# Second recurrence of a four-layer recurrent kernel: gated input, sum and tanh at full width, the leak product on ScalarE

**Profiler page.** The page is one execution under the profiler, slowest core; times in us unless marked ns, Lnnn a source line. Parts: engine busy times, 40 slices in busy tenths (PEclk is TensorE's granted clock), DMA queues, the critical chain, the costliest instruction groups (busy, mean ns, idle before and its releaser), DMA issues.

```text
span 791.8 us, 18600 instructions
## 1 busy us (share of the span) xinstructions
PE 770.0 (97%) x6182; PEld 743.4 (94%) x6182; DVE 639.8 (81%) x1439; ACT 466.0 (59%) x1070; POOL 285.4 (36%) x296
## 2 busy tenths in 40 slices
PE   8999999999999999989999999988999999999996
PEld 8999999999999999878888888977999999999996
DVE  5788888888888887698888888868888888777772
ACT  6344544444444444666777777654676766666664
POOL 3343886555555555300000000025334344344411
PEclk9999999999999999999999999999999999999998
DMA  9955675463333333366777866422445445455543
GB/s 331 319 136 162 175 189 143 126 185 79 80 80 87 81 81 79 102 178 143 192 160 178 210 171 166 116 68 87 93 89 93 107 81 107 93 119 119 119 81 67
DMA packets 119056, 104.41 MB, mean 132 GB/s; under 512 B 72674, under 2 KB 97769, under 8 KB 118882
## 3 DMA queue, kind: packets, MB, share of 16 engines
q1 hardware_dynamic: 107826, 78.19, 36.7%
q0 software_dynamic: 10608, 24.77, 15.4%
q10 hardware_dynamic: 576, 0.92, 0.3%
HBM read 54.30 MB, written 49.68 MB: 131 GB/s over the span
## 4 chain that ended last, share of the span: by engine, by line
PE 88%; DVE 6%; DMA 2%; ACT 2%; issue 1%; POOL 0%; ACTq 0%; DVEq 0%; POOLq 0%; SPq 0%
PE bank L445 35%; PE bank L466 30%; PE bank L602 11%; PE bank L590 10%; PE bank L633 2%; DMA wc<-cmats 1%; DMA ein<-rows 1%; ACT bank L837 1%; DMA yrow<-yrows,slot_i 0%; DVE hsq L1363 0%; DMA rows<-ein,slot_i 0%; DVE wkr L1127 0%; DVE rg L1280 0%; DVE wvr L1127 0%; DMA yrows<-yo 0%
## 5 line engine op out<-in xcount | busy, mean ns | idle before, releaser
L445 PE MATMUL bank<-h,wm 128*128 128x128 f32 x2032 | 248.6, 275 | 0.8 <-ACT h L1005 0.8
L445 PEld LDWEIGHTS bank<-h,wm 128*128 128x128 f32 x2032 | 237.5, 192 | 1.6 <-ACT h L1005 1.1
L466 PE MATMUL bank<-xsp,wr_g 128*128 128x256 f32 x1152 | 166.0, 288 | 0.0
L1588 POOL DMA_INDIRECT yrow<-yrows,slot_i x64 | 73.8, 1154 | 224.3 <-DMA yrows<-yo 200.7
L466 PEld LDWEIGHTS bank<-xsp,wr_g 128*128 128x128 f32 x1152 | 144.0, 189 | 0.0
L602 PEld LDWEIGHTS bank<-wvr,hidr 128*128 128x128 f32 x768 | 94.5, 194 | 6.6 <-issue 6.6
L602 PE MATMUL bank<-wvr,hidr 128*128 128x256 f32 x768 | 96.9, 286 | 3.0 <-DVE hidr L1127 3.0
L590 PE MATMUL bank<-einr,wkr 128*128 128x512 f32 x384 | 93.4, 396 | 1.6 <-DVE einr L1127 1.1
L1539 POOL TENSOR_TENSOR xs<-xs,h 128x256 f32<-128x256 f32 x63 | 46.4, 737 | 128.5 <-DVE h L1297 118.9
L590 PEld LDWEIGHTS bank<-einr,wkr 128*128 128x128 f32 x384 | 70.0, 188 | 20.2 <-ACT hrel L934 5.1
L853 ACT ACTIVATE rg<-bank 128x256 f32<-128x256 f32 x63 | 24.2, 384 | 109.8 <-PE bank L445 109.8
(11 more groups left out here) (143 smaller groups left out, 1264.5 us busy)
## 6 DMA issues: line engine op xcount, KB each, us to landing
rows<-zeros SPq DMA_DIRECT2D x4, 2048.0 KB
wkv<-w_key SPq DMA_DIRECT2D x16, 512.0 KB, 4.5
wkv<-w_value SPq DMA_DIRECT2D x16, 512.0 KB, 5.8
out<-xs SPq DMA_DIRECT2D x31, 256.0 KB, 3.2
out<-h POOLq DMA_DIRECT2D x31, 256.0 KB, 4.2
turned<-quad SPq DMA_DIRECT2D x244, 32.0 KB
ein<-turned SPq DMA_DIRECT2D x61, 128.0 KB
ein<-rows SPq DMA_DIRECT2D x60, 128.0 KB, 5.7
```

The costliest lines, as they stand in the source:

```text
L445: mm = pe.matmul(dst(o), w[:, k, o * P:(o + 1) * P], rhs(k), start=start and o == 0 and k == 0, stop=k == K - 1, skip_group_check=True)
L466: mm = pe.matmul(pair_of(bk)[:, o, :, :], wr_of(m)[:, m % 3, a, k, o * P:(o + 1) * P], rhs(b, k), start=not seeds and (o, k, a, b) == (0, ...
L1588: pool.indirect_dma_start(yrow[:, u, :], None, yrows, bass.IndirectOffsetOnAxis(slot_i[:, t:t + 1], axis=0), bounds_check=zero_row, oob_is ...
```

**Starting point.**

| what | value |
|---|---|
| time, median of three runs (lowest to highest) | 792.88 us (791.55 to 794.63) |
| profiled execution: own time, span | 793.52 us, 791.8 us |
| busy share of the span: PE, PEld, DVE, ACT, POOL | 97%, 94%, 81%, 59%, 36% |
| granted TensorE clock, mean | 0.995 |
| chain that ended last | PE 88%, DVE 6%, DMA 2%, ACT 2% |
| gated input, half a step (VectorE), all steps | 34.0 us in 128, 290 ns each |
| leak times state plus gated input, half a step (VectorE), 540 to 792 us | 38.5 us in 126, 347 ns each |
| sigmoid of the gate, half a step (ScalarE) | 40.1 us in 128, 364 ns each |
| tanh of the second recurrence, half a step (ScalarE), 540 to 792 us | 36.1 us in 126, 310 ns each |
| a 128x256 activation of the first recurrence (ScalarE, line 853) | 384 ns each |
| TensorE's waits that the profile lists, 540 to 792 us | 4.3 us in all: 2.2, 1.1 and 0.2 for a split input (VectorE), 0.8 for the third recurrence's state |

**Reference program.**

```python
def _L2_cond_ref(h_t, z, W, b, alpha):      # the second recurrence, D = 256
    Wh = W[:, :D]
    Wz = W[:, D:]
    leak = 1.0 - alpha
    def step(h, z_t):
        gate = jax.nn.sigmoid(h @ Wh.T + z_t @ Wz.T + b)
        h_new = jnp.tanh(h * leak + gate * z_t)
        return (h_new, h_new)
    _, hs = jax.lax.scan(step, h_t, jnp.swapaxes(z, 0, 1))
    return jnp.swapaxes(hs, 0, 1)
...
x = x + _L0_cond_ref(cond, x, ...)     # gated recurrence
x = x + _L1_cond_ref(x, ids, cond, ...)  # experts
x = x + _L2_cond_ref(cond, x, ...)
x = x + _L3_cond_ref(x, cond, ...)     # h = tanh(h @ Wh + x_t @ Wx + b)
```

**Patch.** Full width on VectorE and in tanh, a product moved to ScalarE.

VectorE's gated input (`gz`) is computed in one operation of 128x256 in place of two of 128x128. The product of the leak and the old state, until now part of VectorE's second operation, becomes a tile of its own (`kept`), made by ScalarE in two halves with a scale for each partition, in ScalarE's list right before the wait for the gate's product. VectorE's sum (`pre`) is one addition of 128x256, and tanh is one operation of 128x256 that releases both halves of the state at once. The two sigmoids stay.

```diff
             def gate2(t, q, s, banks=G):
+                keep(t, s)
                 act.wait_ge(g_mm, t + 1)
                 for k in range(K):
                     act.activation(g2[:, half(k)], pair_of(banks[q])[:, k, s, :], ACT.Sigmoid,
                                    bias=vec[:, V_B2, k:k + 1]).then_inc(g_sig, 1)
 
             def state2(t, s):
+                act.wait_ge(pre_ready, t + 1)
+                act.activation(h2[:, s, :], pre[:, :], ACT.Tanh).then_inc(h2_ready, K)
+
+            def keep(t, s):
+
+                act.wait_ge(leak_ready, 1)
+                act.wait_ge(h2_ready, 2 * t + 2)
                 for k in range(K):
-                    act.wait_ge(pre_ready, 2 * t + k + 1)
-                    act.activation(h2[:, s, half(k)], pre[:, half(k)], ACT.Tanh).then_inc(h2_ready, 1)
+                    a = act.activation(kept[:, half(k)], h2[:, 1 - s, half(k)], ACT.Copy, scale=leak[:, k:k + 1])
+                a.then_inc(kept_ready, 1)
...
             def inner(t, s):
 
-                for k in range(K):
-                    dve.wait_ge(g_sig, 2 * t + k + 1)
-                    dve.tensor_tensor(gz[:, half(k)], g2[:, half(k)], xs[:, bass.ds(t * W + W + k * B, B)], ALU.mult)\
-                       .then_inc(gz_ready, 1)
-                dve.wait_ge(h2_ready, 2 * t + 2)
-                for k in range(K):
-                    dve.wait_ge(gz_ready, 2 * t + k + 1)
-                    dve.scalar_tensor_tensor(pre[:, half(k)], h2[:, 1 - s, half(k)], leak[:, k:k + 1], gz[:, half(k)],
-                                             ALU.mult, ALU.add).then_inc(pre_ready, 1)
+                dve.wait_ge(g_sig, 2 * t + 2)
+                dve.tensor_tensor(gz[:, :], g2[:, :], xs[:, at(t)], ALU.mult).then_inc(gz_ready, 1)
+                dve.wait_ge(kept_ready, t + 1)
+                dve.wait_ge(gz_ready, t + 1)
+                dve.tensor_tensor(pre[:, :], gz[:, :], kept[:, :], ALU.add).then_inc(pre_ready, 1)
```

More of the change, by code:

```diff
@@ L178, in build @@
             g2 = sb("g2", [P, W])
-            gz, pre = sb("gz", [P, W]), sb("pre", [P, W])
+            gz, pre, kept = sb("gz", [P, W]), sb("pre", [P, W]), sb("kept", [P, W])
         x0_in, x1_in, x_in = sem("x0_in"), sem("x1_in"), sem("x_in")
@@ L230, in build @@
         g_mm, g_sig, gz_ready, pre_ready = sem("g_mm"), sem("g_sig"), sem("gz_ready"), sem("pre_ready")
-        wx_in = sem("wx_in")
+        wx_in, kept_ready = sem("wx_in"), sem("kept_ready")
         p3_mm, out_ready, last_stored = sem("p3_mm"), sem("out_ready"), sem("last_stored")
```

**After the run.** Slower: a run takes 1.4% more time than it did.

The changed kernel takes 805.04 us (median of four, 804.12 to 805.08) against 793.60 us for the kernel before in the same measurement: a ratio of 1.0145 (95% interval 1.0121 to 1.0168). It is slower by about 11.5 us, beyond the predicted range.

A forecast was written before the change was run, and what follows sets the result against it. TensorE was taken to set the pace; five or so late steps losing 0.25 us each, and a little more at the start, gave about +1.2 us: 794.0 us, between 791.0 and 798.0.

The forecast's parts named there:

- TensorE sets the pace, so a step costs only what its chain outlasts TensorE's other products.: Second recurrence: TensorE busy all 40.00 us of 40; a step costs only what its gate-to-state chain outlasts TensorE's other products.
- Earlier in the stage the turning of expert rows gives TensorE 0.46 us more per step: Before the stage's end, TensorE's extra 0.46 us per step leaves about 0.2 us spare; only five late steps lose 0.25 each.
- The copy fills an idle gap of 0.21 us, so the sigmoids start 0.36 later.: In ScalarE's list ahead of the sigmoids: a 0.57 us leak-product copy meets 0.21 us idle, delaying the sigmoids 0.36 us.
- the sum: Late-stage chain: 772.62 + 0.57 + 0.63 + 0.86 + 0.4 plus little hand-overs, state at about 775.15, 0.25 us late.
- Hand-overs are little, and the copy takes 0.57 us, as the two tanh of that size do.: In the second recurrence's chain, hand-overs add little; ScalarE's leak-product copy takes 0.57 us, judged by two equal-sized tanh.
- The way to the other side: Hand-overs or ScalarE's fuller list eat 0.2 us spare plus 0.1 in each of some 60 steps: near 799 us; slower 0.21.

**Why the prediction was wrong.**

**The main cause.** The kernel is slower by 1.45% (about 11.5 us) because ScalarE's new copy of leak times state stands in its list ahead of the sigmoids and of the third recurrence's state, where TensorE soon waits for one or the other: in the last stage its weight loads for state products stood still for 9.3 us in place of 1.6, 5.1 of them for the third recurrence's state and 2.5 for the second's. The copy added to the kernel before, alone and read by nobody, cost 0.92% (7.7 us). All of the widening without the copy (the product with the leak left out) cost 0.18% (1.1 us). The two together cost more than their sum (1.10%), which goes with what the traces show. In the late part of the stage full width lengthens the chain from the sigmoids to a usable state from 1.68 to 2.17 us. The next sigmoids then begin 1.25 us after the state in place of 1.74, and in no run do they begin sooner there: nothing is left to take up the copy's delay. With the copy the chain is 0.07 us longer still, since the sum starts 0.10 us after the gated input in place of 0.03; why is open. The excess of some 0.35% is about as large as the uncertainty of the three ratios together; in the late part of the traces it is plain (a pair of steps takes 0.43 us more with the copy alone, 0.01 with the width alone, 0.62 with both).

**TensorE sets the pace, so a step costs only what its chain outlasts TensorE's other products.** Right, and it is why VectorE's 11.4 us of saved work bought nothing. The error was in how long the chain gets, how much room it has, and in taking it for the only chain that TensorE waits for.

**Earlier in the stage the turning of expert rows gives TensorE 0.46 us more per step, so there the longer chain still fits, with about 0.2 to spare, and only five steps or so lose.** This step failed. The row was read at 657 us, where four loads of the turning stand together in every other step and receptance products run in the steps between. From the 34th step on, in the last third of the stage, those products are over and each step has only two of the loads, 0.25 us. So not five steps but nearly all 28 from the 34th to the 62nd lost, 0.3 us each on average: 8.3 of the 10.6 us by which the span grew.

**The copy fills an idle gap of 0.21 us, so the sigmoids start 0.36 later.** This was read from an odd step. There the sigmoids of the changed kernel come 1.25 us after the state, as early as in any run: the copy holds up nothing. In even steps it comes behind a split that itself waits for VectorE's addition, and the sigmoids start 0.46 us after they could. **The third recurrence's state**, next in ScalarE's list after them, was not in the sum at all, and waiting for it is the largest part of TensorE's new idle time (the 5.1 us above); where the copy was added alone, TensorE waited 0.42 us for it in a pair of steps near 740 us. That the place in the list matters was shown by moving the copy: behind the sigmoids it cost as much (804.69 us), while for even steps put ahead of the split, into ScalarE's wait for VectorE, it cost some 5 us less (799.54 us).

**Hand-overs are little, and the copy takes 0.57 us, as the two tanh of that size do.** Both were too small. Between the second sigmoid and the end of tanh lie 1.27 us of work (0.42, 0.43 and 0.42) and 0.34 us of hand-overs; the sum had 0.07. The copy takes 393 ns a half, not tanh's 310, and 0.69 us in all. The Trainium skill, "ScalarE: Activation LUTs", section "What ACT_TABLE_LOAD costs", says that each per-partition pointer operand adds about 93 ns to an activation; the traces agree (83 ns more for the copy, which takes its scale from a tile, than for the tanh of the same size, which takes none).

**The way to the other side** was that hand-overs or ScalarE's fuller list eat the 0.2 us to spare and 0.1 more in each of some 60 steps (799 us). That was the right mechanism with the wrong size: it came to 0.3 us a step in 28 steps and to 1.25 us in all in the 32 before them.

**What fell on the way.** The first theory after the result held the copy for the whole cause and full width for harmless in any form. With the leak product back on VectorE in two halves, and no copy, the kernel took 801.41 us: that chain is about 0.2 us longer than with one wide addition, and as nothing was left to spare, about all of it shows (3.62 us a step, against 3.42). With only the gated input at full width, and sum and tanh released in halves, the late part is at TensorE's pace again, though the kernel took 796.47 us for a loss earlier in the stage. The Trainium skill, "Perfetto Trace Analysis", section "Optimizing Scalar/DVE Operations", advises larger operations where an engine is saturated, and breaking them up where one that isn't makes others wait. The late part of this kernel is of the second kind: VectorE is busy for 30.57 us of 40 there in the kernel before, and ScalarE for 27.43.

**What to carry to other kernels.**

Where another engine sets the pace, an operation moved to a half-idle engine is priced by its place in that engine's list: ask what stands behind it, and whether that is what the pacing engine will wait for next. Operations in halves that hide each other buy spare time, which the row of a wait doesn't show; measure it in every part of a stage and in both steps of a pair, since one part with less filling work can hold most of the loss.

**What the runs showed of the hardware.**

- PE counted as busy for 39.73 us of 40 while it did 8% fewer matmuls (325 in place of 353) at the same clock. The weight loads (37.73 us) and the counts show such waits, the busy share of the matmuls doesn't.
- Twice the width cost VectorE 424 ns in place of 290 and ScalarE's tanh 417 in place of 310. So two halves that overlap with their neighbours in the chain end sooner than one wide operation, although their sum is longer: the first half of the state came 1.68 us after the sigmoids began, the whole of it at full width after 2.17, even with the product with the leak left out.
- A ScalarE copy of 128x128 with a scale for each partition took 393 ns, a tanh of that size without one 310.
- A hand-over in the chain took 0.16 us from ScalarE to VectorE, 0.03 to 0.10 within VectorE, and about 0.1 from VectorE to ScalarE.
